# Blocked attention: scores thirteen key tiles ahead, and the softmax division on GpSimd

## What was changed

In the blocked attention alone, LEAD becomes 13, so that the last maxima of the next head are taken in step 2, and `negative` moves there with them. The sum `(corr + 1) * oS` that was one VectorE instruction becomes two on GpSimd (`divisor`). VectorE still inverts it, in step 7 instead of 6, into one of three buffers. The multiplication by the inverse moves from VectorE (`finish`) to GpSimd (`divide`), at the start of a later head's body. The last head's two parts follow the loop on GpSimd.

```diff
@@ -1896,7 +1896,7 @@
     NTB = S // P
     HALF = S // 2
     NBL = S // BLOCK
-    LEAD = 12
+    LEAD = 13 if blocked else 12
     RT = 32
     KR = 6 * HD
     copies = (0, 64) if KR <= 64 else (0,)
@@ -1932,7 +1932,8 @@
     dcorr = [k.sb(f"{tag}_dcorr{g}", [P, NTB], ctx=ctx) for g in range(3)]
     corr = [k.sb(f"{tag}_corr{g}", [P, NTB], ctx=ctx) for g in range(3)]
     den = k.sb(f"{tag}_den", [P, NTB], ctx=ctx)
-    recip = k.sb(f"{tag}_recip", [P, NTB], ctx=ctx)
+    recip = k.sb(f"{tag}_recip", [P, NTB], ctx=ctx) if not blocked else None
+    recips = [k.sb(f"{tag}_recip{g}", [P, NTB], ctx=ctx) for g in range(3)] if blocked else None
     onorm = [k.sb(f"{tag}_onorm{g}", [P, NTB, HD], ctx=ctx) for g in range(3)]
     stk = {n: nc.dram_tensor(f"{tag}_{n}stk", (N, 3 * HD, S), BF16, kind="Internal").ap() for n in "qk"}
     bank = lambda n: k.psum[:, n, :]
@@ -1945,7 +1946,7 @@
     loaded, m_in = many("loaded", 3), many("m_in", 3, True)
     a_own = mk("a_own")
     if blocked:
-        key_loaded, prev_in = many("key_loaded", 3), mk("prev_in")
+        key_loaded, prev_in, den_in, recip_in = many("key_loaded", 3), mk("prev_in"), mk("den_in"), mk("recip_in")
     else:
         bias_out, bias_in = mk("bias_out"), mk("bias_in")
     rows_in, rows_free = many("rows_in", 2), many("rows_free", 2, True)
@@ -2277,16 +2278,45 @@
             xs = k.X[:, bass.ds(n.of(1), 1), :].rearrange("p n d -> p (n d)")
             nc.gpsimd.tensor_tensor(xs, xs, onorm[n.c % 3][:, :, :].rearrange("p r e -> p (r e)"), ALU.add).then_inc(added, 1)
 
+        def divisor(n):
+            g = n.c % 3
+            p.wait_ge(out_read, n.of(1, 1))
+            p.wait_ge(corr_in, n.of(1, 1))
+            if n.c:
+                p.wait_ge(recip_in, n.of(1))
+            k.plain(p)
+            c_.step(nc.gpsimd.tensor_scalar(den[:, :], corr[g][:, :], 1.0, None, ALU.add))
+            c_.step(nc.gpsimd.tensor_tensor(den[:, :], den[:, :], oS[g][:, :, HD], ALU.mult))
+            c_.restart()
+            p.sem_inc(den_in, 1)
+
+        def divide(n):
+            g = n.c % 3
+            p.wait_ge(recip_in, n.of(1, 1))
+            k.plain(p)
+            dst = O[:, :].rearrange("p (r c) -> p r c", r=NTB)[:, :, bass.ds(n.of(HD), HD)]
+            nc.gpsimd.tensor_tensor(dst, oS[g][:, :, 0:HD], recips[g][:, :].unsqueeze(2).to_broadcast([P, NTB, HD]), ALU.mult).then_inc(normed, 1)
+
         def body(n, c):
+            if blocked and (c is None or c > 1):
+                divide(n.at(-2))
             if c is None or c < N - 1:
                 split_max(n.at(1))
                 stage_v(n.at(1))
+            if blocked and c != 0:
+                divisor(n.at(-1))
             if c != 0:
                 add(n.at(-1))
 
         split_max(Head(0, 0))
         stage_v(Head(0, 0))
         heads(p, body)
+        if blocked:
+            divide(Head(0, N - 2))
+            divisor(Head(0, N - 1))
+            divide(Head(0, N - 1))
+            p.wait_ge(normed, N)
+            p.sem_inc(all_done, 1)
         add(Head(0, N - 1))
         if not blocked:
             p.wait_ge(added, N + 1)
@@ -2355,23 +2385,24 @@
             nc.vector.tensor_reduce(prev[g][:, :], blockmax[g][:, :, 0:NBL - 1], AXX, ALU.min).then_inc(prev_in, 1)
 
         def denominator(n):
-            g = n.c % 3
             v.wait_ge(out_read, n.of(1, 1))
-            if blocked:
-                v.wait_ge(corr_in, n.of(1, 1))
-                k.plain(v)
-                c_.do(nc.vector.scalar_tensor_tensor(den[:, :], corr[g][:, :], 1.0, oS[g][:, :, HD], ALU.add, ALU.mult))
-            elif n.c >= 3:
+            if n.c >= 3:
                 v.wait_ge(added, n.of(1, -1))
                 k.plain(v)
 
         def inverse(n):
-            c_.sync() if blocked else None
-            c_.do(nc.vector.reciprocal(recip[:, :], den[:, :] if blocked else oS[n.c % 3][:, :, HD]))
+            if blocked:
+                v.wait_ge(den_in, n.of(1, 1))
+                if n.c >= 3:
+                    v.wait_ge(normed, n.of(1, -2))
+                k.plain(v)
+                nc.vector.reciprocal(recips[n.c % 3][:, :], den[:, :]).then_inc(recip_in, 1)
+                return
+            c_.do(nc.vector.reciprocal(recip[:, :], oS[n.c % 3][:, :, HD]))
 
         def finish(n):
             g = n.c % 3
-            dst = O[:, :].rearrange("p (r c) -> p r c", r=NTB)[:, :, bass.ds(n.of(HD), HD)] if blocked else onorm[g][:, :, :]
+            dst = onorm[g][:, :, :]
             c_.sync()
             c_.step(nc.vector.tensor_tensor(dst, oS[g][:, :, 0:HD], recip[:, :].unsqueeze(2).to_broadcast([P, NTB, HD]), ALU.mult))
             c_.restart()
@@ -2382,14 +2413,14 @@
                 lead = n.at((x_ + LEAD) // NTB)
                 if c is None or lead.c < N:
                     row_max(lead, (x_ + LEAD) % NTB)
-                if x_ == 3 and blocked and (c is None or c < N - 1):
+                if x_ == (NTB - 1 - LEAD) % NTB and blocked and (c is None or c < N - 1):
                     negative(n.at(1))
                 if c != 0:
-                    if x_ == 5:
+                    if x_ == 5 and not blocked:
                         denominator(n.at(-1))
-                    if x_ == (6 if blocked else 5):
+                    if x_ == (7 if blocked else 5):
                         inverse(n.at(-1))
-                    if x_ == (7 if blocked else 6):
+                    if x_ == 6 and not blocked:
                         finish(n.at(-1))
 
         for R in range(LEAD):
@@ -2397,11 +2428,11 @@
             if R == NTB and blocked:
                 negative(Head(0, 0))
         heads(v, body)
-        denominator(Head(0, N - 1))
+        if not blocked:
+            denominator(Head(0, N - 1))
         inverse(Head(0, N - 1))
-        finish(Head(0, N - 1))
-        if blocked:
-            v.sem_inc(all_done, 1)
+        if not blocked:
+            finish(Head(0, N - 1))
 
     k.add(sync=sync, vector=vector, scalar=scalar, tensor=tensor, gpsimd=gpsimd)
     if blocked:
```

## What the kernel has to compute

```python
def body(carry, kv):                       # one block of 64 keys
    out, m, l = carry
    K_blk, V_blk = kv
    scores = jnp.einsum('bhqd,bhkd->bhqk', Q, K_blk) * SCALE
    M_ij = scores.max(axis=-1, keepdims=True)
    m_new = jnp.maximum(m, M_ij)
    corr = jnp.exp(m - m_new)
    exp_scores = jnp.exp(scores - m_new)
    chunk_sum = exp_scores.sum(axis=-1, keepdims=True)
    l_new = chunk_sum * corr + chunk_sum
    out_new = out * corr + jnp.einsum('bhqk,bhkd->bhqd', exp_scores, V_blk)
    return ((out_new, m_new, l_new), None)
(out, m, l), _ = jax.lax.scan(body, (out0, m0, l0), (Kb, Vb))
return out / l
```

## Baseline

| what | value |
|---|---|
| time, median of 3 runs (lowest, highest) | 2617.99 us (2617.76, 2619.3) |
| profiled execution: its own time, its span | 2618.58 us, 2616.7 us |
| PE, DVE, ACT, POOL busy, share of the span | 78%, 71%, 51%, 20% |
| the 512 block maxima (line 2341): first and last start | 1725.4 us, 2428.8 us |
| their shortest, median and longest duration | 1171, 1218, 1227 ns |

### One profiled run, no edit

The page is one execution under the profiler, slowest core; times in us unless marked ns, Lnnn a source line. Parts: engine busy times, 40 slices in busy tenths (PEclk is TensorE's granted clock), DMA queues, the critical chain, the costliest instruction groups (busy, mean ns, idle before and its releaser), DMA issues.

```text
span 2616.7 us, 63828 instructions
## 1 busy us (share of the span) xinstructions
PE 2051.6 (78%) x20012; PEld 1148.7 (44%) x20012; DVE 1846.0 (71%) x3796; ACT 1330.3 (51%) x2738; POOL 510.7 (20%) x936
## 2 busy tenths in 40 slices
PE   4449875688888768559999984659999999999745
PEld 2336553467777543224444433413333333333434
DVE  4856657755655457758888865569999999999571
ACT  3311105533333220327777763538888888888622
POOL 3322332034444210101111110001111111111203
PEclk9755557899999879869999997769999999999877
DMA  2342210000000000131111100221111111111001
GB/s 58 79 116 68 68 48 13 8 0 0 0 0 0 1 9 0 33 93 32 33 34 31 37 13 3 56 75 36 36 36 37 37 37 37 37 37 34 22 0 32
DMA packets 140879, 86.60 MB, mean 33 GB/s; under 512 B 67338, under 2 KB 120211, under 8 KB 140756
## 3 DMA queue, kind: packets, MB, share of 16 engines
q1 hardware_dynamic: 140756, 84.95, 12.3%
HBM read 57.01 MB, written 27.26 MB: 32 GB/s over the span
## 4 chain that ended last, share of the span: by engine, by line
PE 47%; DVE 29%; issue 9%; ACT 6%; DMA 3%; SPq 2%; POOL 2%; DVEq 1%; POOLq 0%; ACTq 0%; PEldq 0%
PE psum L2131 9%; DVE ba_blockmax L2341 8%; PE psum L2109 8%; PE psum L2120 6%; DVE X L1296 2%; PE psum L2140 2%; PE psum L659 2%; DVE dn_arena L939 1%; ACT tt_sg L1649 1%; DVE tt_aT L1704 1%; PE psum L648 1%; DMA ba_qs<-ba_mparts 1%; PE psum L1611 1%; PE psum L682 1%; PE psum L1620 1%
## 5 line engine op out<-in xcount | busy, mean ns | idle before, releaser
L2341 DVE TENSOR_REDUCE ba_blockmax<-psum 128x16 f32<-128x1024 f32 x512 | 607.5, 1215 | 58.0 <-PE psum L2109 37.5
L2213 ACT ACTIVATE ba_pt<-psum 128x512 f32<-128x512 f32 x1024 | 554.2, 597 | 104.3 <-PE psum L2120 87.9
L2109 PE MATMUL psum<-ba_ks,ba_qs 64*128 64x512 bf16 x1024 | 343.7, 416 | 65.3 <-DMA ba_qs<-ba_mparts 22.1
L2343 DVE TENSOR_REDUCE sa_negmax<-psum 128x1 f32<-128x1024 f32 x256 | 304.4, 1221 | 85.6 <-PE psum L2109 77.8
L2213 ACT ACTIVATE sa_pt<-psum 128x512 f32<-128x512 f32 x512 | 269.9, 599 | 116.1 <-PE psum L2120 113.3
L2131 PE MATMUL psum<-ba_pt,ba_vh 128*32 128x256 f32 x4096 | 314.5, 390 | 0.1
L2120 PE MATMUL psum<-ba_qs,ba_ks 64*128 64x512 bf16 x1024 | 313.6, 380 | 0.8 <-DMA ba_qs<-ba_mparts 0.4
L2109 PEld LDWEIGHTS psum<-ba_ks,ba_qs 64*128 64x128 bf16 x1024 | 116.8, 148 | 256.9 <-issue 254.3
L2109 PE MATMUL psum<-sa_ks,sa_qs 96*128 96x512 bf16 x512 | 207.2, 410 | 27.7 <-DMA sa_ks<-sa_kstk 24.4
L2120 PE MATMUL psum<-sa_qs,sa_ks 128*128 128x512 bf16 x512 | 194.4, 383 | 1.5 <-ACT sa_pt L2213 1.5
L2131 PEld LDWEIGHTS psum<-ba_pt,ba_vh 128*32 128x32 f32 x4096 | 92.3, 108 | 154.5 <-issue 146.5
(11 more groups left out here) (475 smaller groups left out, 3860.7 us busy)
## 6 DMA issues: line engine op xcount, KB each, us to landing
ba_qs<-ba_qstk SPq DMA_DIRECT2D x128, 48.0 KB
ba_ks<-ba_kstk SPq DMA_DIRECT2D x128, 48.0 KB
dn_pst<-dn_arena SPq DMA_DIRECT2D x32, 128.0 KB, 2.5
dn_tst<-dn_arena SPq DMA_DIRECT2D x8, 512.0 KB, 5.8
dn_arena<-dn_tst SPq DMA_DIRECT2D x8, 512.0 KB, 4.1
dn_arena<-dn_pst SPq DMA_DIRECT2D x8, 512.0 KB, 5.4
ba_qs<-ba_qstk SPq DMA_DIRECT2D x128, 32.0 KB
ba_ks<-ba_kstk SPq DMA_DIRECT2D x128, 32.0 KB
```

Of the source, the lines that this page charges most:

```text
L2109: last = nc.tensor.matmul(bank(2 * slot + h), qs[b][0:KP, :].rearrange("p (a r) -> p r a", r=NTB)[:, r, :], ks[b][0:KP, h * HALF:(h + 1) * ...
L2213: nc.scalar.activation(pt[x_][:, :, h * P:(h + 1) * P].rearrange("p j (a m) -> p j a m", m=2), bank(4 + slot).rearrange("p (a j m) -> p j ...
L2341: ins = nc.vector.tensor_reduce(blockmax[g][:, r, :], src.rearrange("p (n s) -> p n s", s=BLOCK), AXX, ALU.max, negate=True)
L2343: ins = nc.vector.tensor_reduce(negmax[g][:, r:r + 1], src, AXX, ALU.max, negate=True)
```

## Timing with the edit

Change in run time: -1.4%.

The kernel takes 2583.28 us (median of 4 runs, 2581.96 to 2584.91) against 2617.97 us; the ratio is 0.9859, with a 95% interval of 0.9848 to 0.9871. That is 34.7 us less; the two medians alone give 0.9867, inside that interval. The profiled execution took 2582.86 us, its span is 2581.1 us, 35.6 us less than the span before.

What follows compares the result with a forecast made beforehand. It took three nearly full engines waiting on one another in a ring as the bound, no sole limit; 0.57 us less over some 62 steady heads is 35 us, less about 1 us, giving 2583 us, between 2558 and 2604.

Steps and rivals of the forecast that it cites:

- one ring: In steady heads, nearly full engines hand waits round through maxima, split, DMA and key scores; no engine is the sole limit.
- The prediction's sum: Steady heads of about 10.35 us, 0.57 us less; over some 62 heads 35 us, less about 1 us: 2583 us.
- the 10.35 us: Expected steady head: what remains is PE's busy 10.3 us, or VectorE's 10.0 less 0.3 to 0.4 plus remaining PE waits.
- The maxima one step earlier: In each head, maxima complete one step, 1.2 us, earlier, more than the 0.31 us a matmul waited for their DMA.
- The room on VectorE: VectorE loses sum (164 ns), division (216 ns) and its 0.3 us wait; with overlap it wins some 0.6 us a head.
- GpSimd off the path: GpSimd, busy 11.17 us of 100, gets three small operations; results are wanted a step or more later, so no delay.
- The strongest way to the other side: GpSimd's new operations delay the maxima's split or slow VectorE's maxima: 0.2 us lost per head, about 2630 us; slower: 0.07.
- Start and end: Outside the steady heads, a longer start and the final hand-over cost about 1 us of the gain.

## Looking back

### Why the prediction was right

**The main cause.** A head of the blocked attention was held by two waits that stood side by side: VectorE's wait for the end of its own division, and TensorE's wait for the DMA that brings the next head's maxima. A head took 11.01 us before. With either wait alone gone it still took about 10.9 us, and only when both were gone did it fall to about 10.4 us. The lead of thirteen alone measured a ratio of 0.9967 to the kernel before, the move to GpSimd alone 0.9969, together 0.9859: by the medians 7.6 and 7.4 us apart, 34.7 us together. That each half works through its wait was shown by taking the wait away in another manner. With the lead of thirteen and the division left on VectorE, but no wait for its end, the ratio was 0.9861. With GpSimd and a lead of twelve, but each part of the maxima sent as soon as it existed, it was 0.9853. With a lead of twelve and only the wait for the division's end gone, it was 0.9956: one wait removed, and the other holds the head.

The prediction named both waits and took both away, but as two things in one ring. It did not say that either half alone would give almost nothing; that came out of the runs.

**The size of the gain.** The prediction's sum was a head of 10.35 us instead of 10.9, 0.57 us less; over some 62 heads 35 us, less 1 us for start and end; 2583 us. Measured were 2583.28 us, with heads of 10.39 after 11.01 us by the starts of the maxima. That the sum came so near is in part luck, in two places. The heads gave 39.9 us and not 35, and the start and the end took 4.3 us and not 1, so two errors nearly cancel. And the 10.35 us rested on TensorE's busy time, 94.59% of a head of 10.9 us, or 10.3 us, taken as what remains. It is no floor. With the head of 11.01 us it comes to 10.4 us, which is as long as the whole head after the change, and in that head TensorE was busy for 97.5%, or 10.1 us, and still waited at times. TensorE's busy time before thus fell with the head; the ends of matmuls are modelled, so some waiting may be counted in it. Adding savings would have done worse all the same: the 0.6 and 0.31 us that the prediction named make 0.9 us a head, the two halves measured apart 0.26 us, and it was 0.62 us.

**The maxima one step earlier.** The prediction said that a step earlier is 1.2 us, more than the 0.31 us that TensorE waited. It held: from 1900 to 2200 us TensorE waited 8.1 us for that DMA before, and not at all after. Sending each part of the maxima at once, with the lead left at twelve, ended the issue of the DMAs 0.71 us sooner after the reduction, and that removed the wait as well; so it was the time for the DMA that counted, and not another effect of the longer lead.

**The room on VectorE.** The prediction said that VectorE wins 0.6 us a head, counting the sum (164 ns), the division (216 ns) and the wait behind it (0.3 us), with some overlap. The part that counted was the wait. With the sum and the division kept on VectorE and the wait alone gone, beside the lead of thirteen, the kernel measured 0.9861 against 0.9859 for the whole change. The maximum behind the division started 0.13 us after the division's start instead of 0.47 us, so the wait was worth 0.34 us. The sum and the division themselves delay the maxima by about 0.08 us each, an estimate from the starts in that run, so VectorE won about 0.5 us and not 0.6. In the traces a head is still 0.10 us longer in that run (10.49 against 10.39 us), which over 64 heads would be 6 us; the interval of that run's ratio (0.9838 to 0.9884) is as wide, so the times neither show nor exclude it. Moving the arithmetic to GpSimd was thus worth some 6 us of the 35 at most by these traces; mainly it was one way to be rid of the wait.

**GpSimd off the path.** The prediction said that its three new operations (296, 243 and 210 ns) stay off the path. They did: from the reduction of the maxima to the first operation of their split it takes 0.48 us after the change (2059.81 to 2060.29), and as long before, where that reduction started at 2056.28:

```profile
2056.76 0.19 POOL L2251 CAST ba_mparts<-ba_negmax 128x8 bf16<-128x8 f32 x1 [8.53 <-DVE ba_negmax L2354]
```

The strongest way to the other side, a later split or slower maxima at 0.2 us a head, did not come about; the maxima took 1215 ns before and 1218 ns after. The Trainium skill, SBUF — State Buffer, section "Who interferes with whom", says that a VectorE instruction with at most one input in SBUF and outside its two-port modes does not contend with GpSimd; these maxima read PSUM, and the trace agrees by those two durations, although GpSimd's busy time rose from 11.2 to 18.9 us of 100.

**Start and end.** About 1 us was allowed for a longer start and the final hand-over. Behind the last maximum the kernel takes 2.5 us longer, and the first maximum comes 1.8 us later. One step more of the lead leaves one step more behind the last maximum, an eighth of a head, 1.3 us. Both stretches also hold parts of the program that the change does not touch, and in the traces of the five experiments they vary by as much (the first maximum at 1726.0 to 1729.6 us, 187.8 to 193.4 us behind the last), so what the change costs there is not shown. It is small beside the 39.9 us that the heads gave.

**Left open.** What holds the head now was not tested. In the change and in the two other kernels without the two waits, TensorE still waits about 0.26 us a head for VectorE's maxima (7.5 to 7.6 us in 29 waits over 300 us), and VectorE 0.25 to 0.33 us at a time for TensorE.

### What to carry to other kernels

When several engines are over 90% full and hand waits round in rings, list every wait that recurs once per iteration, and expect that some are alternatives: remove one and the other still holds the iteration, so each half of a change may measure almost nothing (here 0.3% each, 1.4% together). Do not add up the savings. The busy time of the fullest engine sized the gain better here, but it is no floor: per head it fell itself, from 10.4 to 10.1 us, when the waits went. And before moving work off an engine, look whether the cost is the work or a wait for its own end: letting the instruction signal its own completion, with more buffers for its operand, gave here, within 6 us of 35, what a move to another engine gave.

### What the runs showed of the hardware

- VectorE starts an instruction before the one in front has ended, if nothing makes it wait: three maxima of about 1.2 us each took 3.48 us, and the maximum behind a division of 0.22 us started 0.13 us after the division's start. A program's wait for that division's own end made it 0.47 us. With a lead of thirteen, these 0.34 us on an engine that was idle for 8% of the time were worth 0.4 us of a head (10.89 to 10.49 us).
- The same product of 128 x 64 numbers took 216 ns on VectorE and 296 ns on GpSimd, 1.4 times as long. The Trainium skill, GPSIMD Engine Reference, section "4.1 Engine selection", gives about twice for operations with two inputs; here the measured ratio is smaller. The longer time cost nothing that the runs show: the program next waits for the result in a later head, and the split of the maxima started no later.
- The three small DMAs of the maxima took 1.76 us to issue one after another. Sending each part when it was ready began the issue 0.75 us earlier (0.88 instead of 1.63 us behind the reduction) and ended it 0.71 us earlier, which was worth as much as a whole step of lead (ratios 0.9853 and 0.9859).
